# Position table, token bias and norm parameters brought in by TensorE, and patch groupings shared anew, in a small vision block

**Profiler page.** The page is one execution under the profiler, slowest core; times in us unless marked ns, Lnnn a source line. Parts: engine busy times, 40 slices in busy tenths (PEclk is TensorE's granted clock), DMA queues, the critical chain, the costliest instruction groups (busy, mean ns, idle before and its releaser), DMA issues.

```text
span 102.1 us, 2781 instructions
## 1 busy us (share of the span) xinstructions
PE 83.5 (82%) x1093; PEld 71.7 (70%) x1093; DVE 72.4 (71%) x191; ACT 47.6 (47%) x109; POOL 58.1 (57%) x84
## 2 busy tenths in 40 slices
PE   4997999797799696999989169999999999953400
PEld 2376899695687366679868059999999999842300
DVE  5849768677398969987797667389536767968520
ACT  0095930042634164696791031995646942442300
POOL 7603247603599999999992920597630940750320
PEclk9999999999999999999999985999999999999555
DMA  2999968949991212110000000000000000012011
GB/s 40 387 347 316 274 108 260 149 161 391 324 321 53 45 41 57 40 32 6 0 0 0 3 0 6 0 0 0 0 6 0 0 3 0 0 29 74 0 48 55
DMA packets 9932, 9.13 MB, mean 89 GB/s; under 512 B 3648, under 2 KB 8896, under 8 KB 9920
## 3 DMA queue, kind: packets, MB, share of 16 engines
q1 hardware_dynamic: 8384, 7.52, 26.1%
q10 hardware_dynamic: 1536, 1.44, 4.7%
HBM read 7.91 MB, written 0.52 MB: 83 GB/s over the span
## 4 chain that ended last, share of the span: by engine, by line
PE 38%; POOL 29%; DVE 13%; issue 7%; ACT 5%; ACTq 4%; POOLq 1%; DVEq 0%
PE bank L344 32%; POOL w_lo L1307 5%; POOL ternary_space L1341 5%; PE bank L336 5%; POOL w_lo L1348 4%; POOL hb_space L1398 3%; POOL xhat L1383 3%; POOL xhat L1384 3%; ACTq L745 2%; ACT early_r L753 2%; DVE early L1142 2%; POOL rstd L1312 1%; ACTq L743 1%; DVE stats L974 1%; DVE early_r L932 1%
## 5 line engine op out<-in xcount | busy, mean ns | idle before, releaser
L344 PE MATMUL bank<-early_r 128*128 128x256 f32 x88 | 12.8, 295 | 1.0 <-DVE early_r L932 0.5
L344 PE MATMUL bank<-late_r,w_hi 128*128 128x256 f32 x64 | 12.4, 306 | 0.9 <-ACT late_r L856 0.9
L344 PEld LDWEIGHTS bank<-early_r 128*128 128x128 f32 x88 | 11.4, 197 | 1.5 <-DVE early_r L932 0.8
L865 ACT ACTIVATE ff_space<-bank,b1c 128x256 f32<-128x256 f32 x16 | 8.1, 504 | 7.6 <-PE bank L344 7.6
L1317 POOL TENSOR_TENSOR rstd<-var,neg_half 128x1 f32<-128x1 f32 x7 | 3.9, 553 | 12.7 <-DVE var L1177 12.7
L344 PEld LDWEIGHTS bank<-late_r,w_hi 128*128 128x128 f32 x64 | 10.3, 214 | 1.1 <-issue 1.1
L336 PE MATMUL bank<-cst,early 128*128 128x128 f32 x44 | 7.6, 293 | 3.5 <-DVE early L1142 2.1
L336 PEld LDWEIGHTS bank<-cst,early 128*128 128x128 f32 x44 | 5.3, 149 | 5.7 <-DVE early L1142 2.5
L776 ACT ACTIVATE early<-turned_rows 128x64 f32<-128x64 f32 x16 | 4.1, 255 | 10.7 <-DVE turned_rows L970 10.5
L1312 POOL TENSOR_TENSOR rstd<-var,neg_half 128x2 f32<-128x2 f32 (+1 forms) x5 | 3.9, 787 | 8.0 <-DVE var L984 4.6
L446 PEld LDWEIGHTS bank<-AT,early 128*32 128x32 f32 x240 | 4.3, 109 | 6.0 <-ACT early L776 4.2
(11 more groups left out here) (143 smaller groups left out, 232.4 us busy)
## 6 DMA issues: line engine op xcount, KB each, us to landing
ff_space<-in_L_attn_W_dram SPq DMA_DIRECT2D x2, 1024.0 KB, 10.6
early<-in_x_dram SPq DMA_DIRECT2D x3, 512.0 KB, 6.9
early<-in_L_tok_W_dram ACTq DMA_DIRECT2D x3, 256.0 KB, 3.3
x<-in_L_tok_pos_emb_dram ACTq DMA_DIRECT2D x4, 128.0 KB, 9.0
out_dram<-early SPq DMA_DIRECT2D x4, 128.0 KB
cst<-in_consts_dram SPq DMA_DIRECT2D x1, 456.0 KB, 4.8
a_in<-in_L_attn_A_dram SPq DMA_DIRECT2D x1, 256.0 KB, 9.7
proj_in<-in_L_attn_Wb_dram SPq DMA_DIRECT2D x1, 256.0 KB, 10.5
```

Source lines behind the costliest of these rows:

```text
L344: ins = nc.tensor.matmul(dst, lhs[i][a], rhs[i][b], start=first and n == 0, stop=last and n == len(passes) - 1, skip_group_check=check)
L865: ins = nc.scalar.activation(dst, bank[j % 4][:, (j // 4) * D:(j // 4 + 1) * D], ACT.Gelu, bias=b1c[:, j:j + 1])
```

**Old kernel.**

| what | before |
|---|---|
| median of three runs | 105.14 us (104.06 to 107.11) |
| profiled execution, own time | 105.07 us |
| its span | 102.1 us |
| TensorE busy (matmul / weight load) | 83.5 us / 71.7 us |
| VectorE, ScalarE, GpSimd busy | 72.4, 47.6, 58.1 us |
| median from issue to landing: images (3 x 512 KB) | 6.9 us |
| the same: patch weights (3 x 256 KB) | 3.3 us |
| the same: position rows (4 x 128 KB) | 9.0 us |

**Reference program.**

```python
p   = x.reshape(B, 3, 4, 16, 4, 16).transpose(0, 2, 4, 1, 3, 5).reshape(B, 16, 768)
h   = einsum('bnf,of->bno', p, W) + b + pos_emb            # 512 rows of 256
xn  = layernorm(h) * ln1_w + ln1_b
# gate: top 4 of 16 tokens by h @ Wg; attention with one key/value head and 16 query heads;
# a 16-step scan  s = tanh(s @ A.T + xn_t @ Wb),  y = s @ Wc + Dp * xn_t
x2  = h + (attention + y) * mask + h * skip_gate * (1 - mask)
h   = layernorm(h + x2 + gelu((layernorm(x2) * ln2_w + ln2_b) @ W1 + b1) @ W2 + b2)
out = layernorm(h + quantised(h @ hadamard) @ ternary(weight).T)
```

**Modification.**

- The position table (16 rows) and the token bias (one row) are loaded as 17 rows of 256, behind the first chunk of patch weights on the same queue. GpSimd builds a 17 x 512 selector from ones and the identity. Four fp32 products of selector and table open the sums in the four PSUM banks, both pairs ahead of the transposes of units 4 to 8. The five broadcast loads of 128 KB and GpSimd's four adds are gone.
- VectorE takes the moments of pair one and two from PSUM; ScalarE copies the rows from PSUM to `h` once the variance is there. For the second pair these copies stand ahead of the first tanh.
- The norm parameters and b1 come as 24 rows of 128, are turned by one transpose and copied by ScalarE, in place of five loads with one element per partition.
- Patch groupings: ScalarE does (0,1) after its first rounding, and (2,1); GpSimd does (1,0), (1,1) and (2,0); VectorE keeps only (0,0).
- The order of the front's transposes and products changes, and the warming products write bank 7.

```diff
-                    if part == 0:
-                        pe.wait_ge(*((x_grouped_dve, 1), (x_grouped_dve, 2), (x_grouped_act, 2))[c])
-                    elif c == 0:
-                        pe.wait_ge(x_grouped_act, 1)
-                    else:
-                        pe.wait_ge(x_grouped_pool, c)
+                    pe.wait_ge(*{(0, 0): (x_grouped_dve, 1), (0, 1): (x_grouped_act, 1), (1, 0): (x_grouped_pool, 1),
+                                 (1, 1): (x_grouped_pool, 2), (2, 0): (x_grouped_pool, 3), (2, 1): (x_grouped_act, 2)}[c, part])
...
-                                  [(tokWT_hi[:, k], tokWT_lo[:, k])], first=(k == 0), last=(k == KT - 1))
+                                  [(tokWT_hi[:, k], tokWT_lo[:, k])], first=False, last=(k == KT - 1))
...
+            def token_biases(p):
+                pe.wait_ge(ld_pos, 32)
+                pe.wait_ge(sel_ready, 1)
+                for t in (2 * p, 2 * p + 1):
+                    nc.tensor.matmul(bank[t][:, 0:D], token_sel[:, tile_cols(t)], token_bias[:, :], start=True, stop=False)
...
             for u in (1, 2, 3):
                 unit_transposes(u)
-            patch_product(0, 0)
+            token_biases(0)
+            token_biases(1)
             unit_transposes(4)
             unit_transposes(5)
+            patch_product(0, 0)
+            unit_transposes(6)
             patch_product(1, 0)
-            unit_transposes(6)
             unit_transposes(7)
             unit_transposes(8)
             for k in range(2, KT):
                 patch_product(k, 0)
+            pe.wait_ge(ld_param, 80)
+            tr(bank[7][:, 0:4 * C + FJ], param_rows[:, :], ident[0:4 * C + FJ, 0:4 * C + FJ]).then_inc(params_T, 1)
             for k in range(0, KT - 2):
                 patch_product(k, 1)
...
-            for c in range(CH):
+            def load_patch_weights(c):
                 act.dma_start(w_in[:, c], tok_W.rearrange("(a p) (c f) -> p c a f", p=P, c=CH)[:, c]).then_inc(ld_w[c], 16)
-            for k in range(TPT):
-                act.dma_start(pos_rows[k * B:(k + 1) * B], tok_pos.rearrange("(t k) d -> k t d", k=TPT)[k]
-                              .partition_broadcast(B)).then_inc(ld_pos, 16)
-            act.dma_start(tok_b_row[:], tok_b.partition_broadcast(P)).then_inc(ld_pos, 16)
-            act.wait_ge(ld_x[0], 16)
-            group_patches(nc.scalar, 0, 1).then_inc(x_grouped_act, 1)
+
+            load_patch_weights(0)
+            act.dma_start(token_bias[0:T], tok_pos[:, :]).then_inc(ld_pos, 16)
+            act.dma_start(token_bias[T:T + 1], tok_b.unsqueeze(0)).then_inc(ld_pos, 16)
+            load_patch_weights(1)
+            load_patch_weights(2)
             for u in range(len(units)):
                 act.wait_ge(unit_T, u + 1)
                 src, hi, _lo = unit_views(u)
                 nc.scalar.copy(hi, src).then_inc(unit_hi, 1)
-                if u == 5:
-                    act.wait_ge(ld_x[2], 16)
-                    group_patches(nc.scalar, 2, 0).then_inc(x_grouped_act, 1)
+                if u in (0, 5):
+                    c = u // 2
+                    act.wait_ge(ld_x[c], 16)
+                    group_patches(nc.scalar, c, 1).then_inc(x_grouped_act, 1)
...
+            act.wait_ge(params_T, 1)
+            nc.scalar.copy(params[:, :], bank[7][:, 0:4 * C + FJ]).then_inc(params_ready, 1)
+
+            def token_rows(p):
+                act.wait_ge(var1, p + 1)
+                for t in (2 * p, 2 * p + 1):
+                    nc.scalar.copy(h[:, t], bank[t][:, 0:D]).then_inc(h_ready, 1)
+
+            token_rows(0)
...
             nc.scalar.copy(AT[:].rearrange("p k n -> p (k n)"), bank[5][:, :]).then_inc(a_ready, 1)
+            token_rows(1)
             tanh_step(0)
...
-                nc.vector.tensor_tensor(h[:, t], bank[t][:, 0:D], pos_rows[:, t], ALU.add).then_inc(h_ready, 1)
...
-                dve.wait_ge(h_ready, t + 1)
-                return moments(h[:, t], t)
+                dve.wait_ge(tok_done, t + 1)
+                return moments(bank[t][:, 0:D], t)
...
-            n_gate = gate_score(0, None)
             norm1_rows(0)
+            n_gate = gate_score(0, None)
             norm1_features(0)
...
-            for c in range(1, CH):
+            n_ones = step(nc.gpsimd.memset(token_sel[:], 1.0))
+            pool.wait_ge(ld_ident, 16)
+            after(n_ones)
+            nc.gpsimd.tensor_copy(token_sel[0:T].rearrange("q (t b) -> q t b", b=B),
+                                  ident[0:T, 0:T].unsqueeze(2).to_broadcast([T, T, B])).then_inc(sel_ready, 1)
+            for c, part in ((1, 0), (1, 1), (2, 0)):
                 pool.wait_ge(ld_x[c], 16)
-                group_patches(nc.gpsimd, c, 1).then_inc(x_grouped_pool, 1)
-            pool.wait_ge(ld_pos, 80)
-            for t in range(NT):
-                nc.gpsimd.tensor_tensor(pos_rows[:, t], pos_rows[:, t], tok_b_row[:], ALU.add).then_inc(pos_ready, 1)
+                group_patches(nc.gpsimd, c, part).then_inc(x_grouped_pool, 1)
```

More of the change, by code:

```diff
@@ L135, in vit_block @@
         wpos, wneg = carve(ternary_space, (C, D), (C, D))
-        tok_b_row = sb("tok_b_row", [P, D])
         turned_rows = sb("turned_rows", [P, 2, C, B])
         had = sb("had", [P, C, D], F32R)
[L139 to L143, removed]
+        param_rows = sb("param_rows", [4 * C + FJ, P])
+        params = sb("params", [P, 4 * C + FJ])
+        ln1w, ln1b, ln2w, ln2b = [params[:, i * C:(i + 1) * C] for i in range(4)]
+        b1c = params[:, 4 * C:]
+        token_sel = sb("token_sel", [T + 1, R])
+        token_bias = sb("token_bias", [T + 1, D])
         wg_row = sb("wg_row", [P, D])
@@ L167, in vit_block @@
         hc = x2
-        pos_rows = x2
         xn_space = sb("xn_space", [P, C * R])
@@ L215, in vit_block @@
         ld_ident, ld_cst, ld_pos, ld_a = sem("ld_ident"), sem("ld_cst"), sem("ld_pos"), sem("ld_a")
-        pos_ready, zeros_dve, zeros_pool = sem("pos_ready"), sem("zeros_dve"), sem("zeros_pool")
+        sel_ready, zeros_dve, zeros_pool = sem("sel_ready"), sem("zeros_dve"), sem("zeros_pool")
         ld_x = [sem(f"ld_x{c}") for c in range(CH)]
         ld_w = [sem(f"ld_tok{c}") for c in range(CH)]
-        ld_ln, ld_wb, ld_wkv, ld_wq = sem("ld_ln"), sem("ld_wb"), sem("ld_wkv"), sem("ld_wq")
+        ld_param, params_T, params_ready = sem("ld_param"), sem("params_T"), sem("params_ready")
+        ld_wb, ld_wkv, ld_wq = sem("ld_wb"), sem("ld_wkv"), sem("ld_wq")
         ld_wc, ld_wo, ld_rows, ld_gates, ld_fw = sem("ld_wc"), sem("ld_wo"), sem("ld_rows"), sem("ld_gates"), sem("ld_fw")
@@ L291, in _ @@
                 sp.dma_start(x_in[:, c], x.rearrange("b c (i r) w -> c b i (r w)", i=NP)[c]).then_inc(ld_x[c], 16)
+            for i, src in enumerate((ln1_w, ln1_b, ln2_w, ln2_b)):
+                sp.dma_start(param_rows[i * C:(i + 1) * C], src.rearrange("(a p) -> a p", p=P)).then_inc(ld_param, 16)
+            sp.dma_start(param_rows[4 * C:], b1.rearrange("(a p) -> a p", p=P)).then_inc(ld_param, 16)
             sp.dma_start(a_in[:], A.rearrange("(a p) n -> p a n", p=P)).then_inc(ld_a, 16)
@@ L296, in _ @@
             sp.dma_start(wg_row[:], Wg.rearrange("d a -> (d a)").partition_broadcast(P)).then_inc(ld_gates, 16)
-            for dst, src in ((ln1w, ln1_w), (ln1b, ln1_b), (ln2w, ln2_w), (ln2b, ln2_b)):
-                sp.dma_start(dst[:], src.rearrange("(a p) -> p a", p=P), allow_slow_non_contiguous=True).then_inc(ld_ln, 16)
             for i, src in enumerate((Wk, Wv)):
@@ L309, in _ @@
             sp.dma_start(w1_in[:], W1.rearrange("(a p) n -> p a n", p=P)).then_inc(ld_w1, 16)
-            sp.dma_start(b1c[:], b1.rearrange("(a p) -> p a", p=P), allow_slow_non_contiguous=True).then_inc(ld_w1, 16)
             sp.dma_start(w2_in[:], W2.rearrange("(a p) n -> p a n", p=P)).then_inc(ld_w2, 16)
@@ L386, in norm1_transposes @@
                     pe.wait_ge(unit_lo, 8)
+                    pe.wait_ge(params_ready, 1)
                 else:
@@ L398, in keep_clock @@
                 for i in range(n):
-                    nc.tensor.matmul(bank[3][:, :], warm[:, 0:P], warm, start=True, stop=True)
+                    nc.tensor.matmul(bank[7][:, :], warm[:, 0:P], warm, start=True, stop=True)
             pe.wait_ge(warm_ready, 1)
@@ L762, in weights_hi @@
                 ins.then_inc(done, 1)
-            act.wait_ge(ld_ln, 64)
+            act.wait_ge(params_T, 1)
[5 more added lines that the diff above has]
+            token_rows(0)
+            act.wait_ge(params_ready, 1)
             def norm1(p):
@@ L809, in _ @@
             tanh_step(6)
-            weights_hi(ld_w1, 32, [(w1_hi[:, 0], w1_in[:, 0])], w1_hi_ready)
+            weights_hi(ld_w1, 16, [(w1_hi[:, 0], w1_in[:, 0])], w1_hi_ready)
             tanh_step(7)
@@ L813, in _ @@
             tanh_step(8)
-            weights_hi(ld_w1, 32, [(w1_hi[:, 1], w1_in[:, 1])], w1_hi_ready)
+            weights_hi(ld_w1, 16, [(w1_hi[:, 1], w1_in[:, 1])], w1_hi_ready)
             def gated_rows(t):
```

(17 more changed lines are left out.)

**Estimate beforehand.** TensorE's own stream was taken to set the front's pace: four products add 2.2 us, 0.7 us of waiting fills, about 0.8 us returns, second pair even, scan 0.2 to 0.7 us later. Forecast 105.4 us, 8 in 10 between 103.7 and 106.9.

**After the run.** Run time went up by 3.2%.

| what | before | changed |
|---|---|---|
| median | 105.91 us (104.06 to 107.11, four runs) | 109.07 us (107.77 to 113.97, four runs) |
| ratio to before, 95% interval | | 1.0318 (1.0241 to 1.0395) |
| second comparison, on another occasion | 104.81 us (103.42 to 107.64, 19 runs) | 109.99 us (108.54 to 110.48, four runs); 1.0445 (1.0228 to 1.0663) |

The change makes the kernel slower, by 3 to 4%. The ratios with an interval compare only the faster executions of each kernel, as both also have executions some per cent slower; the medians take in all.

What follows compares the result with a forecast made beforehand.

Steps and rivals of the forecast that it cites:

- the waiting it counted: TensorE, 8.20 to 15.89 us: only about 0.7 us is waiting, for images and regroupings, which lighter traffic and new sharing can fill.
- lighter traffic: Loads in the front: with 640 KB of broadcasts gone, part of TensorE's 0.7 us of waiting can be filled.
- The strongest way to slower: Front to scan: no waiting filled and the copies' full cost on the scan, about 107.5 us; slower by over 2%: 0.16.
- the four fp32 products: TensorE, first pair's stretch: four products of 256 columns add about 2.2 us, as two took 1.13 us.
- The first pair's products ended: TensorE, end of the first pair: about 1.5 us later than 15.89 us, with 0.7 us of waiting filled.
- the 36 patch products and 20 transposes: TensorE, 8.20 to 15.89 us: 4.3 and 2.7 us of work, about 7.0 of 7.7 us.
- The step from there to the turned rows of that pair: First pair after its products: VectorE's adds leave (0.42 us), first tile's moments overlap (0.35 us and more), about 0.8 us back.
- the copies and the saved add: Second pair: saved add and overlapped moments (0.7 us) against two copies of about 0.37 us ahead of first tanh, about even.
- the scan began: Start of the scan, which sets the rest: 0.2 to 0.7 us later, from a first tanh at 23.91 us.
- The rival to the fast side: Front: images land so much sooner without 640 KB of broadcasts that it all moves up, about 103 us; over 2% faster: 0.14.

**Why the prediction was wrong.**

The forecast was 105.4 us, hardly any change, with a range up to 106.9 us. Measured were 109.07 us, a ratio of 1.032 to the kernel before, and 109.99 us (1.045) on another occasion.

**The main cause.** The second chunk of patch weights, 256 KB, came too late. The two new loads of 17 KB in all were put between the first and the second weight chunk on the same issue queue; the second chunk was then issued at 2.4 us instead of 1.2 us, and landed 7.6 us after issue, at 10.0 us, instead of about 3.3 us after it. TensorE, whose program has the transposes of that chunk next, stood idle for 2.7 us ahead of them. Behind the gap its granted clock went to half from 12 to 18 us, and that cost 3.2 us more. With the second chunk's load alone moved back ahead of the small ones, and all else as changed, the kernel took 104.46 us against 104.81 us before (ratio 0.9976, 0.992 to 1.0032). With warming products in the gap and the load as late as ever, the clock stayed full, the patch products of the first pair of token tiles ended at 19.2 instead of 22.4 us, and the kernel took 106.5 us.

**The step that failed.** The prediction took the weight chunks' landing times as unchanged, without saying so: the waiting it counted was for images and regroupings only. It counted what the loads bring in bytes (640 KB less of broadcasts) and called lighter traffic a help, and it never asked what the order of issue does. The trace of the kernel before held the warning: three weight chunks issued 0.5 us apart had taken 3.0, 3.3 and 7.2 us to land, and since TensorE's fourth unit started at 7.6 us, the late one was the third, issued at 1.7 us, after two others and amid the images. By these rows a chunk issued still later, at 2.4 us, could be estimated to take as long as that one and so to land at 9.6 us, for work that starts at 7.4 us when the chunk is there in time. It landed at 10.0 us.

**The strongest way to slower was another one.** The prediction named added products that fill no wait, and copies of the rows at full cost, together 107.5 us. Neither made the loss: with the weights in time the same products and copies are in the kernel, and it is as fast as before (104.46 against 104.81 us).

**The terms of the sum, seen with the weights in time.** In the trace with the second chunk's load moved ahead, the four fp32 products took 1.99 us, forecast 2.2 us. The first pair's products ended at 16.5 us, 0.6 us later than before, where 1.5 us were forecast. The 0.7 us of waiting that had been counted there are filled: TensorE has no wait left in that stretch. Beyond that the products were 0.2 us cheaper, the fourth unit's transposes ahead of them ended 0.2 us sooner (8.0 and not 8.2 us), and the 36 patch products and 20 transposes took about 6.6 us (9.84 to 16.48) where 7.0 had been counted. The step from there to the turned rows of that pair, forecast to shrink by 0.8 us, shrank by about 0.5 us (from 4.7 to 4.2 us), because TensorE's own work, the second pair's 24 products and the transposes of A, now ended last. For the second pair the copies and the saved add were called even; from the end of its last product to the first tanh it was 1.93 us before (21.98 to 23.91) and is 1.63 us (22.07 to 23.70), 0.3 us less. So the scan began at 23.70 us, 0.2 us earlier than before, where 0.2 to 0.7 us later had been forecast.

**Images sooner.** The rival to the fast side was that the images land sooner without the broadcasts. In the changed kernel's two traces the second and third image chunks' regroupings on GpSimd began at 8.0 and 9.8 us, and at 8.6 and 10.3 us, instead of 8.9 and 11.0 us. That the missing broadcasts did it is not shown: in the kernel before with only the two small loads added, and all broadcasts still there, they began at 8.4 and 10.2 us. The whole front did not move up in any case, as the weights were the last to arrive.

**What stays open.** Whether the second chunk landed late for its later issue alone, or also for the two transfers ahead of it on its queue: the third chunk of the kernel before, issued at 1.7 us with no small load ahead, took 7.2 us as well, but no run delays the issue with nothing in front. And how much the four products cost when the images come evenly: without them the kernel took 104.62 us against 104.78 us with them on another chip, but the one trace without them was held up by a late first image chunk.

**What to carry to other kernels.**

A load's cost is its place in the order of issue as much as its bytes: when a small load is put ahead of a large one that feeds the first busy engine, work out when the large one will now land from what the chunks issued that late took, and put the small one behind, or on another queue. A wait of TensorE can be charged twice, once as the gap and once as a slower clock after it (2.7 and 3.2 us here); where a gap can't be avoided, products that keep TensorE busy gave the second part back. And before a change of many parts is judged, undo its load order alone: here one line was the whole loss, and the rest made no difference that the times show (ratio 0.9976, 0.992 to 1.0032).

**What the runs showed of the hardware that was not expected.**

- A weight chunk issued 1.2 us later, behind two small loads, landed 5.5 us later (at 10.0 us instead of about 4.5), with the DMA engines moving 329 GB/s from 4 to 7.4 us and 371 GB/s from there to 10 us.
- The clock fell 1.4 us after TensorE was busy again, not in the gap: it was 1.00 from 7.4 to 11.4 us, with the gap from 7.4 to 10.05, and then 0.50 to 18.2 us, through unbroken work.
- The length of one gap didn't decide whether the clock fell. Without the four products TensorE had gaps of 1.77 and 0.51 us, and the clock stayed at 1.00 to 22 us; in the kernel before with two small loads added it had gaps of 1.39 and 0.47 us, and the clock was at 0.50 from 10.6 to 13.8 us.
- Landing times move between executions of like loads: the first image chunk was regrouped from 6.04 us in one trace and from 7.86 us in another, on another chip, with the same loads in the same order.
